# A fused language-model tower: other order of expert steps, rows split two steps ahead, consecutive tokens in the final sums, fillers in routing, own-key term on both row halves

**Trace summary.** One profiled execution on the slowest core, in us unless ns is written; L12 is line 12 of the kernel. 1 busy time (PEld: TensorE's weight loads), 2 busy tenths in 40 slices (PEclk: granted clock), 3 DMA queues, 4 the chain that ended last, 5 costly groups with the idle time before them and its releaser, 6 DMA issues.

```text
span 760.3 us, 15315 instructions
## 1 busy us (share of the span) xinstructions
PE 593.8 (78%) x3868; PEld 485.1 (64%) x3869; DVE 409.4 (54%) x1097; ACT 354.7 (47%) x850; POOL 379.4 (50%) x484
## 2 busy tenths in 40 slices
PE   3589999999999999999999984077777787778820
PEld 2467777776777777677767763066666677767720
DVE  5645786777668677766866765132323323232205
ACT  1356677567657756765776651032223222222200
POOL 6422446545744654474464224326566655655650
PEclk9789999999999999999999987565887655555555
DMA  4910111011011101100100000222221111110029
GB/s 84 183 37 8 30 37 42 13 32 40 20 29 35 42 12 32 40 21 28 35 14 14 7 10 15 54 42 53 53 55 44 44 40 39 39 31 20 22 78 272
DMA packets 72785, 33.21 MB, mean 44 GB/s; under 512 B 53494, under 2 KB 65782, under 8 KB 72758
## 3 DMA queue, kind: packets, MB, share of 16 engines
q1 hardware_dynamic: 61846, 23.41, 13.7%
q0 software_dynamic: 8704, 9.06, 3.7%
q10 hardware_dynamic: 2208, 0.42, 0.3%
HBM read 20.63 MB, written 12.22 MB: 43 GB/s over the span
## 4 chain that ended last, share of the span: by engine, by line
PE 56%; DVE 18%; issue 10%; ACT 8%; DMA 3%; SPq 2%; POOL 1%; DVEq 1%; POOLq 0%; ACTq 0%
PE bank L598 20%; PE ps_z L598 13%; PE ps_scores L598 11%; PE bank L945 4%; PE bank L775 3%; ACT probs_t L1287 3%; ACT v_odd L1135 2%; ACT v_even L1137 2%; DVE x_parts L1755 2%; DVE x_parts L1752 2%; PE bank L797 1%; PE bank L691 1%; DMA ew_high<-expert_out 1%; PE bank L641 1%; DVE y_tok L1458 1%
## 5 line engine op out<-in xcount | busy, mean ns | idle before, releaser
L588 POOL DMA_INDIRECT expert_out<-y_rows,ends x144 | 139.5, 969 | 111.2 <-DVE y_rows L1764 73.2
L543 POOL DMA_INDIRECT sorted_rows<-rows,slot_u x128 | 131.3, 1026 | 51.8 <-issue 43.1
L945 PE MATMUL bank<-ident,x_parts 128*128 128x128 f32 x144 | 33.9, 381 | 66.8 <-DVE x_parts L1755 66.8
L432 POOL TENSOR_SCALAR one_hot<-ids_sb,atom_no 100x512 bf16<-100x512 int32 x16 | 25.8, 1612 | 112.2 <-PE bank L598 101.5
L945 PEld LDWEIGHTS bank<-ident,x_parts 128*128 128x128 f32 x144 | 22.5, 192 | 77.8 <-issue 77.8
L598 PE MATMUL ps_z<-v_odd,probs_t 128*128 128x66 f32 x512 | 68.2, 277 | 1.1 <-ACT probs_t L1152 0.7
L1764 DVE TENSOR_TENSOR y_rows<-bank,ends 128x256 f32<-128x256 f32 x36 | 15.3, 425 | 95.4 <-PE bank L598 95.4
L598 PEld LDWEIGHTS ps_z<-v_odd,probs_t 128*128 128x128 f32 x512 | 62.9, 193 | 2.2 <-issue 1.0
L598 PE MATMUL bank<-ew_sb,probs 128*128 x288 | 59.8, 380 | 2.8 <-ACT probs L1280 2.8
L598 PEld LDWEIGHTS bank<-ew_sb,probs 128*128 128x128 f32 x288 | 59.0, 301 | 4.3 <-issue 4.2
L1274 ACT ACTIVATE x_t<-bank 128x512 fp32r<-128x512 f32 x36 | 21.5, 597 | 85.2 <-PE bank L945 85.2
(11 more groups left out here) (256 smaller groups left out, 1497.1 us busy)
## 6 DMA issues: line engine op xcount, KB each, us to landing
pads<-sorted_rows SPq DMA_DIRECT2D x144, 33.0 KB, 1.8
rel_sb<-_fside_BSS_rel_dist_dram SPq DMA_DIRECT2D x32, 128.0 KB, 2.7
ids_sb<-in_x_dram SPq DMA_DIRECT2D x16, 200.0 KB
expert_out<-y_rows,ends POOLq DMA_INDIRECT x144, 2.1
ew<-in_L_ffn_w_dram SPq DMA_DIRECT2D x4, 512.0 KB, 9.4
sorted_rows<-rows,slot_u POOLq DMA_INDIRECT x128, 2.2
ew<-expert_out SPq DMA_DIRECT2D x4, 512.0 KB, 6.5
ew_high<-expert_out SPq DMA_DIRECT2D x4, 512.0 KB, 7.3
```

The costliest lines, as they stand in the source:

```text
L432: pool.tensor_scalar(one_hot[:].rearrange("p b (two t) -> p b two t", two=2), ids_sb[:].rearrange("p b (t two) -> p b two t", two=2), atom ...
L543: pool.indirect_dma_start(sorted_rows, bass.IndirectOffsetOnAxis(ap=slot_u[:, k, b:b + 1], axis=0), rows[:, k, b, :], None).then_inc(rows_ ...
L588: pool.indirect_dma_start(expert_out, bass.IndirectOffsetOnAxis(ap=ends[:, q, u, 1:2].bitcast(U32), axis=0), y_rows[:, q, u, :], None).the ...
L945: last = pe.transpose(ps_g0[:, u * P:(u + 1) * P], x_parts[:, q % 2, u, :, :].rearrange("p i f -> p (i f)"), ident[:])
```

**Old kernel.**

| | before |
|---|---|
| time, median of 3 (us) | 765.73 |
| time of the profiled execution (us) | 762.09 |
| span of the profiled execution (us) | 760.3 |
| mean granted TensorE clock | 0.821 |
| TensorE matmul busy (us) | 593.8 |
| VectorE / ScalarE / GpSimd busy (us) | 409.4 / 354.7 / 379.4 |

**Computes.**

```python
# token stage
weighted = where(adj & ~eye, rel_dist, 0)
x = concat([atom_embed[ids], einsum('bij,bjd->bid', weighted, neighbor_embed[ids]) * w_rd])
h = silu(layernorm(x @ w1 + b1) * gamma + beta) @ w2 + b2
# attention, 8 heads of 32, on y = layernorm(h)
allowed = (j < i) & (j % 2 == 1) | (i == j)
pattern = softmax(where(allowed, q @ k.T * scale, -inf))
h = h + (pattern @ v) @ W_O + b_O
# experts, on x = layernorm(h): 16 experts, hidden 128, top 2
probs = softmax(x @ gate_w + gate_b); top 2, scaled to sum to 1
out = h + sum over the two: weight * ((silu(x @ w1[e]) * (x @ w2[e])) @ w3[e])
```

**Change tried.**

- Own-key term: `v_even`, `p_diag` and `pv_even` hold the two sequences of a pair on the two halves of the partitions instead of side by side on one; the matmul that adds the term is a call of its own, `own_key`, after both sequences of a pair, and no longer the last of each `attend`.
- The calls within a group's `body` stand in another order on all four engines (ScalarE's is left out of the diff below); the three filler matmuls in it are gone; the masks are made one group ahead instead of two.
- Fillers (matmuls whose result is not used) stand in the prologue, in the gate of the last group, in routing (14 and 67) and in the first round of the expert stage.
- Expert steps: TensorE's order in a step is `up`, `down` of the step before, `turn` of the next, `turn_hidden` of this one. VectorE splits the rows two steps ahead. ScalarE loads half of the first step's rows.
- Final sums: each partition holds 64 consecutive tokens. The rows of `resid` are stored into `out` during the loop (`store_base`), read back in the new layout in the expert stage, and the sum is made in six chunks (8, 14, 16, 14, 8 and 4 rows for each partition) in place of four of 16.

```diff
+        CUTS = [0, 8, 22, 38, 52, 60, NB]
+        CHUNKS = [slice(a, b) for a, b in zip(CUTS, CUTS[1:])]
+        NCH = len(CHUNKS)
+        tokens = out.rearrange("b t f -> (b t) f").rearrange("(p r) f -> p r f", p=P)
+        assert NCH <= QB and NB > CUTS[-2]
+        base_rows = resid[:, 0:NB // 2, :, :].rearrange("p b i f -> p (b i) f")
...
+            def store_base(g):
+                for p in range(2):
+                    wait(sp, h2_ready[p], g + 1)
+                passed_by(sp)
+                for par in range(2):
+                    sp.dma_start(out[bass.ds(g * GB, GB), par::2, :].rearrange("b t f -> t b f"),
+                                 resid[par * HALF:(par + 1) * HALF, bass.ds(g * GB, GB), 0, :]).then_inc(resid_moved, 16)
+            for g in range(2, 5):
                 load_pairs(g)
                 load_ids(g)
+            with sp.Fori(5, NG) as g:
+                load_pairs(g)
+                load_ids(g)
+                store_base(g - 5)
+            for g in range(NG - 5, NG):
+                store_base(g)
...
-            wait(sp, pads_written, 16 * NE)
             wait(sp, experts_loaded, 16 * 6)
             wait(sp, table_ready, 1)
+            first = sp.value_load(tile_table[0:1, 0:1], min_val=0, max_val=RADIX * RADIX - 1)
+            wait(sp, pads_written, 16 * NE)
+            wait(sp, rows_sent, 128 * NG)
...
-            for c in range(NCH):
+            for c, at in enumerate(CHUNKS):
                 for k in range(TOPK):
-                    sp.dma_start(picked_out[k][:, c * CB:(c + 1) * CB, :],
-                                 expert_out[k * NTOK:(k + 1) * NTOK, :].rearrange("(p b) f -> p b f", b=NB)[
-                                     :, c * CB:(c + 1) * CB, :]).then_inc(x_loaded[c], 16)
-            for c in range(NCH):
+                    sp.dma_start(picked_out[k][:, at, :],
+                                 expert_out[k * NTOK:(k + 1) * NTOK, :].rearrange("(p r) f -> p r f", p=P)[:, at, :])\
+                      .then_inc(x_loaded[c], 16)
+            for c, at in enumerate(CHUNKS):
                 wait(sp, out_ready, c + 1)
-                for par in range(2):
-                    sp.dma_start(out[c * CB:(c + 1) * CB, par::2, :].rearrange("b t f -> t b f"),
-                                 resid[par * HALF:(par + 1) * HALF, c * CB:(c + 1) * CB, 0, :]).then_inc(stored, 16)
-            sp.wait_ge(stored, 32 * NCH)
+                sp.dma_start(tokens[:, at, :], picked_out[0][:, at, :]).then_inc(resid_moved, 16)
+            sp.wait_ge(resid_moved, 32 * NG + 16 + 16 * NCH)
...
-            step(pool.iota(dest[:], pattern=[[NTOK, 2], [1, GB]], base=0, channel_multiplier=NB))
+            for par in range(2):
+                step(pool.iota(dest[par * HALF:(par + 1) * HALF, :, :], pattern=[[NTOK, 2], [P, GB]], base=par,
+                               channel_multiplier=2))
...
                 if there(g, -2):
                     fill(g - 2)
                 if there(g, 1):
+                    mask_cast(g + 1)
+                    mask_product(g + 1)
+                    one_hots(g + 1)
                     mask_own(g + 1)
-                if there(g, 2):
-                    one_hots(g + 2)
                 if there(g, -2):
                     route(g - 2)
                     send(g - 2, 0, 4)
-                if there(g, 2):
-                    mask_cast(g + 2)
-                if there(g, -2):
                     send(g - 2, 4, 8)
-                if there(g, 2):
-                    mask_product(g + 2)
...
-                wait(pe, pv_ready[b // 2], g + 1)
                 for j in range(4):
-                    mm(ps_z[:, par, j * w:(j + 1) * w], probs_t[:, par, j, :], v_odd[:, b, j, :, :], start=(j == 0))
-                mm(ps_z[0:HALF, par, 0:4 * w], ident[0:HALF, 0:HALF],
-                   pv_even[:, b // 2, par * H:(par + 1) * H, :].rearrange("p h d -> p (h d)"),
-                   start=False).then_inc(z_done[b], 1)
+                    last = mm(ps_z[:, par, j * w:(j + 1) * w], probs_t[:, par, j, :], v_odd[:, b, j, :, :],
+                              start=(j == 0), stop=False)
+                last.then_inc(z_done[b], 1)
+            def own_key(g, p):
+                wait(pe, pv_ready[p], g + 1)
+                passed_by(pe)
+                for par in range(2):
+                    at = slice(par * HALF, (par + 1) * HALF)
+                    last = mm(ps_z[0:HALF, par, 0:H * (DH + 1)], ident[at, at],
+                              pv_even[at, p, :, :].rearrange("p h d -> p (h d)"), start=False)
+                last.then_inc(own_done, 1)
...
...
                 if there(g, -1):
                     project_out(g - 1, 1)
                 values(g, 2)
+                if there(g, 1):
+                    tok_embed(g + 1)
                 values(g, 3)
                 if there(g, 1):
                     tok_weighted(g + 1)
                 scores(g, 1)
+                if there(g, 1):
+                    tok_neighbors(g + 1)
                 turn_probs(g, 0)
-                if there(g, 1):
-                    tok_neighbors(g + 1)
-                attend(g, 0)
                 if there(g, -1):
                     gate_y(g - 1)
                 turn_probs(g, 1)
+                attend(g, 0)
                 if there(g, -1):
                     gate(g - 1)
                 if there(g, 1):
                     tok_z(g + 1)
                 attend(g, 1)
+                if there(g, 1):
+                    h_bias(g + 1)
+                own_key(g, 0)
                 turn_probs(g, 2)
-                if there(g, 1):
-                    h_bias(g + 1)
                 turn_z(g, 0)
                 if there(g, 1):
                     tok_w2(g + 1)
...
                 if there(g, -1):
                     rank(g - 1)
                 turn_probs(g, 3)
-                if there(g, 2):
-                    tok_embed(g + 2)
                 attend(g, 2)
                 if there(g, 1):
                     turn_y(g + 1)
                 attend(g, 3)
-                keep_streaming(g, 3)
-                if there(g, 1):
+                own_key(g, 1)
+                if there(g, 1):
+                    keys(g + 1, 1)
                     keys(g + 1, 0)
-                    keys(g + 1, 1)
                 turn_z(g, 1)
                 if there(g, 1):
+                    even_qk(g + 1, 1)
                     even_qk(g + 1, 0)
-                    even_qk(g + 1, 1)
...
             project_out(NG - 1, 1)
+            wait(pe, v_ready[2], NG)
+            keep_streaming(ps_g0[:], 10)
             gate_y(NG - 1)
+            keep_streaming(ps_g0[:], 2)
             gate(NG - 1)
+            keep_streaming(ps_g0[:], 11)
             rank(NG - 1)
...
+            keep_streaming(ps_g0[:], 14)
             wait(pe, dve_route, 1)
             for j in range(2):
                 mm(ps_pt[0:1, j * HALF:(j + 1) * HALF], tile_vals[:, j:j + 1], pair_of[:], start=(j == 0))
                 last = mm(ps_pt[0:1, P + j * 32:P + (j + 1) * 32], tile_vals[:, 2 + j:3 + j], quad_of[:],
                           start=False)
             last.then_inc(table_psum, 1)
+            keep_streaming(ps_g0[:], 67)
...
-                wait(pe, x_split, i * QB + q + 1)
                 wait(pe, *ago(xt_ready, i, q, 1))
+                passed_by(pe)
+                if isinstance(i, int) and i == 0 and q:
+                    keep_streaming(ps_g0[:], 2)
+                wait(pe, x_split, 2 * (i * QB + q) + 2)
                 passed_by(pe)
...
             def turn_hidden(i, q):
+                wait(pe, *ago(ht_ready, i, q, 1))
+                passed_by(pe)
+                if isinstance(i, int) and i == 0:
+                    keep_streaming(ps_g1[:], 3 if q == 0 else 2)
                 wait(pe, *ago(hid_ready, i, q, 0))
-                wait(pe, *ago(ht_ready, i, q, 1))
+                passed_by(pe)
...
             def round_(i, first=False, last=False):
-                experts = {q: experts_of(i * QB + q) for q in ((-2, -1) if not first else ())}
+                experts = {-1: experts_of(i * QB - 1)} if not first else {}
                 for q in range(QB):
                     experts[q] = experts_of(i * QB + q)
-                    if first and q < 2:
-                        up(i, q, experts[q])
-                        turn(i, q + 1)
-                        if q == 0:
-                            turn_hidden(i, 0)
-                        else:
-                            down(i, 0, experts[0])
-                        continue
+                    up(i, q, experts[q])
+                    if q >= 2 or not first:
+                        down(*at(i, q - 1), experts[q - 1])
                     if q + 1 < QB:
                         turn(i, q + 1)
                     elif not last:
                         turn(i + 1, 0)
-                    if q >= 3 or not first:
-                        down(*at(i, q - 2), experts[q - 2])
```

(175 more changed lines are left out.)

66 lines of the change are left out of this document (24 added, 42 removed).

**Estimate beforehand.** It took TensorE to bound the attention loop, and GpSimd's stores, near TensorE's lower-level step, the expert stage once the split wait went. Terms -12 -44 -5 -3 = -64 us, from 765.7 to 702 us, range 684 to 724.

**After the run.** Faster: a run takes 6.1% less time than it did.

| | before | after |
|---|---|---|
| time, median (us) | 767.87 of 4 runs | 728.74 of 4 runs (716.72 to 740.18) |
| ratio to before, 95% interval | | 0.9388 (0.924 to 0.9535) |
| profiled execution: time, span (us) | 762.09, 760.3 | 716.72, 715.0 |
| mean granted TensorE clock | 0.821 | 0.935 |
| first indirect store to end of last (us) | 231.4 | 186.6 |

Some executions of either kernel run longer, with a lower granted clock; the ratio leaves them out, and the medians don't. On the 765.73 us of before, 0.9388 is 718.9 us.

The account below looks back on a forecast made before the run.

Parts of the forecast that it names:

- the main term: Expert stage, 36 steps: splitting two steps ahead removes TensorE's wait for VectorE's split; 5.2 us a step, 187 us, -44 us.
- -12 in the attention loop: Attention loop, 16 groups: reordering, dropping three fillers and halving VectorE's own-key product take 0.7 us a group, -12 us.
- -5 in the tail: Tail, 735.6 to 760.3 us: whole runs per partition and a small last chunk give -5 us.
- -3 in the prologue and at the first rows: Prologue and start of the expert stage: earlier first rows and the prologue changes give -3 us.
- the next limit at GpSimd: Expert stage: GpSimd's stores, 0.96 us each with 0.30 us between, are the next floor at 5.04 us a step.
- Fillers in routing matter little: Routing, ahead of the expert stage: fillers matter little, as both TensorE clock levels end near GpSimd's floor.
- The step at the lower level: Expert stage at TensorE's lower level (0.50): its work for a step is 5.35 us, without the 1.3 us wait.

**Why the prediction was right in the main term and wrong in the others.**

**What it is about.** The prediction was 702 us (684 to 724) from 765.7: -44 us in the expert stage, -12 in the attention loop, -5 in the tail, -3 in the prologue and at the first rows. Measured were 728.74 us as the median of four, and 0.9388 of the time before (0.924 to 0.9535), which is 718.9 us. The latter lies in the range, the median above it. The direction and the main term held, the sum was too large by some 17 us. Between the two profiled executions it was -45.3 us: against the forecast of -64 the loop fell short by 14.3 us, the prologue and first rows by 2.8, and the tail by 2.4, while the stage gave 0.8 more.

**The main cause.** Splitting the rows two steps ahead, together with TensorE's order up, down, turn, turn of hidden, took away the wait of TensorE for VectorE's split: 51.2 us in 33 waits of the stage before, none after. The time from the first to the last indirect store fell from 231.4 to 186.6 us, -44.8 us, where -44 were forecast. With the new expert stage and its fillers alone put into the kernel before, the kernel took 715.11 us and the stage 187.1 us. With the rows split only one step ahead, and all else as in the kernel after, TensorE waited 46.7 us for the split in 34 steps, the stage took 245.4 us, and the kernel 793.74 us, against 770.52 us for the kernel before. So the early split is necessary, and the order without it loses. Whether the early split would do as much with TensorE's old order was not tried.

**The floor.** The prediction put the next limit at GpSimd, 5.04 us a step, and took 5.2 us as a middle between that and TensorE's step at the lower clock level. The limit was right, the middle was not what happened: TensorE's step came to 4.52 us at the higher level, GpSimd's first step took 8.0 us and its other 35 took 5.10 us each, with no idle time over 0.52 us, and its last store was issued 24 us after the last up product had ended. That 36 x 5.2 came within 1 us of the measured 186.6 is luck in part, since 35 steps at 5.10 us are 3.5 us less than at 5.2, and the first step made up for most of it. One cast of 0.62 us more in each GpSimd step made the stage 16.3 us longer. The Trainium skill, GPSIMD Engine Reference, section 8 (Key points), says that indirect DMAs can be issued only by GpSimd; no run here tried another engine.

**The fillers.** "Fillers in routing matter little" held for the new order: without the fillers behind the loop the stage took 185.9 us, at the same mean clock of 0.86. Put into the kernel before, with its order kept, they gave about 2% (ratio 0.9803, 0.9704 to 0.9902), which the prediction did not see. In the one trace of that kernel they did not hold the level: it was 0.96 in the 26 us ahead of the stage and 0.50 from 586 to 626 us. The mean granted clock of the stage went with the wait for the split: 0.58 and 0.59 in the old order without and with fillers, 0.64 in the new order with the rows split one step ahead, 0.86 in the kernel after. The Trainium skill, TensorE: Matmul & The Clock Gate, section "A second HAM failure mode: psum-queue depth-cycling", says of one kernel that short, frequent idle times between groups of matmuls made the clock go to and fro between its two levels. The traces agree: in the kernel before, where the longest wait for the split was 2.0 us, the level was 0.50 from 512 to 532 us, 0.83 from 542 to 552 us, and 0.50 again from 632 us on.

**The step at the lower level** was sized at 5.35 us from TensorE's work alone. A step of the kernel after took 5.61 us there (two up products at 625.33 and 630.94). It did not show in the time, because TensorE was ahead of GpSimd's row of stores.

**The step that failed: the loop, -12 us.** It was put at 0.7 us a group (16 x 0.7 is 11.2, not 12), as a share of TensorE's idle time, without asking what the new order makes TensorE wait for. The busy time did fall, from 148.14 to 138.30 us in six groups, but the span of those six groups rose from 159.21 to 161.08 us: 26.5 against 26.8 us a group. From the first row maximum of the first group to that of the last, the loop took 401.4 us against 399.1, 2.3 us more where 12 less were forecast. The waits that ended last are other ones and longer. From 46 to 440 us, in the list of waits (us in total, times, longest), before:

```profile
PE bank L797 <- DVE zn L1539: 9.1, 14, 0.7
PE bank L641 <- ACT v_even L1137: 8.0, 14, 0.6
PE bank L598 <- ACT v_even L1137: 5.8, 14, 0.4
```

and after:

```profile
PE bank L821 <- DVE zn L1579: 12.5, 12, 1.1
PE bank L713 <- DVE y_tok L1497: 9.5, 14, 0.7
PE bank L615 <- DVE parts_t L1507: 8.0, 15, 0.5
PE bank L791 <- ACT probs_t L1189: 7.6, 15, 0.8
PE bank L663 <- ACT v_even L1174: 7.1, 14, 0.5
PE bank L686 <- ACT v_even L1174: 4.5, 13, 0.4
```

TensorE's busy time fell by 1.6 us a group, 0.82 of them the three fillers, and its idle time grew by 2.0, mostly in waits for VectorE and ScalarE, which have almost the same work as before (VectorE 116.39 and 118.03 us busy in those six groups). Halving the own-key product saved 0.23 us of VectorE each time (0.70 to 0.47 us, 12 times from 256 to 416 us), but the subtraction ahead of it became twice as many calls (1.9 to 3.7 us in all), and the small operation that takes a query's own score into the row maximum took 0.38 us in place of 0.17 on the same shape; why, isn't shown. Five more fillers a group, put into two of these waits, made it no better: 27.1 us a group, ratio 0.9543. Which of the loop's changes brings the new waits was not tried one by one.

**The prologue and the first rows, -3 us,** came to -0.2. The kernel after reached its first group 1.7 us later (first row maximum at 41.99 against 40.30), and its last at 443.38 against 439.41; from there to the first indirect store it was 1.9 us faster (62.9 us against 64.8).

**The tail, -5 us,** was -2.6. From the last sum to the end it took 3.0 us in place of 7.5, as hoped from the small last chunk and whole runs. But the last sum itself ended 19.1 us after the last indirect store in place of 17.2. The reads go out as twelve transfers in place of eight, all ahead of the first store, and issuing them took 7.3 us in place of 3.8 (694.18 to 701.51, and 736.87 to 740.64); no run tried whether that is the cause.

**What stays open.** The executions of the kernel after spread from 716.7 to 740.2 us, those with the old loop and the new expert stage from 712.5 to 721.6. The new loop ran into stretches at a lower clock in two of four traces (0.90 from 46 to 100 us and 0.94 from 100 to 180 and 340 to 420 us when the split was one step ahead, with the first store 13 us later than in the kernel after; 0.96 from 100 to 180 us in the kernel without fillers behind the loop), while three traces with the old loop show 1.00 from 100 to 420 us. That may be a reason for part of the spread and of the 13.6 us between the medians (some 8 us by the ratios). It isn't shown: the trace with fillers in the loop had 1.00 there, yet its kernel spread by 14 us.

**What to carry to other kernels.**

When a step waits for an operand that another engine could prepare earlier, move the preparation ahead together with the new order: here the new order without the early split was slower than the old order. Before a sum is written, find the engine that is next in line and price its step: 36 steps at GpSimd's 5.04 us are 181 us, within 6 us of the 186.6 us measured. Idle time on the busiest engine of a loop is no estimate of a gain: list which waits end last in the new order, for here 1.6 us of matmuls less in a group came with 2.0 us more of idle time.

**What the runs showed of the hardware.**

- TensorE's clock came up without fillers when the steps had no wait for the split, and stayed low on average when they had one. With no fillers the new order's stage began at 0.50 and went to 0.87 to 0.91. The old order, begun at 0.96 behind fillers, fell to 0.50 with 1.4 us of wait in a step of 6.7 us.
- A short wait in every step does not settle the level by itself. The kernel before has that wait from the start of the stage, and its level first rose from 0.50 and fell back later (0.50 from 632 to 672 us):

```profile
532.00:542.00 10.00, 7.81 (x41) 6.55 (x41) 2.90 (x8) 2.97 (x6) 5.05 (x7) 0.78 0.21 48
542.00:552.00 10.00, 7.30 (x44) 6.75 (x44) 3.10 (x10) 2.28 (x4) 6.71 (x8) 0.83 0.26 58
```

- In the kernel after, at each of the five turns of the loop of rounds (every six steps) TensorE stood 1.3 to 1.9 us under "issue" ahead of the up product, 1.79 us at 587.51 and 1.85 us at 617.63. Behind it the level could fall: up and down took 2.14 and 1.89 us at 589.30, and 1.83 and 1.97 us at 619.48, against 1.81 and 0.99 us at 600.13. What TensorE's queue does in that time, the profile doesn't show.
- Indirect stores of GpSimd issued back to back take 0.96 us and leave 0.30 us between; another GpSimd operation fits into the gap, so that 0.62 us of work cost 0.49.
